# Attention b weighs its values in one piece of 512 tokens, the opening of attention a is reordered, and two stage ends lose their clearing

### What does this kernel compute?

```python
x = x + attn_a(layernorm(x), Wq, Wk, Wv, Wo)      # 16 heads, 4 KV heads, D = 128
x = x + ffn(layernorm(x), w1, w2, w3)             # ternary weights, hidden 1408
x = x + attn_b(layernorm(x), w*_codes, w*_scales, bq, bk, bv, bo)
x = x + ffn(layernorm(x), w1, w2, w3)

# attn_b, 16 heads of 128, 512 tokens a batch
q, k, v = (x @ (codes * repeat(scales, 32)) + bias  for each)
attn = softmax(einsum("bqhd,bkhd->bhqk", q, k) / sqrt(128))
out = einsum("bhqk,bkhd->bqhd", attn, v) @ Wo + bo

# attn_a: half of a causal softmax attention with rotary q, k,
# and half of a gated linear attention
o = 0.5 * softmax(causal(rope(q) @ rope(k).T * scale)) @ v + 0.5 * o_gla
S = S * exp(g_t) + k_t v_t ;  o_gla_t = softmax(q_t) @ S ;  g = log_sigmoid(k) / 16
```

### What does the change do?

- Attention b weighs all 512 tokens of a step at once, at the end of the step or, deferred, in the next step behind its query projection. From step 10 on, where a step is at least the third of its pass, a query projection is made in two halves of two of the four 128-row parts of the sum: the first half stands in the step before, where the first half of the weighing stood, the second half at the old place.
- In the first pass the statistics of four tiles move from step 1 to steps 1 and 3, with what follows from them.
- Attention a's opening: the transfer of the third batch is issued ahead of the stores; the log gates of the first keys are made one step earlier; the statistics of the third batch are all made in step -4; the first gated queries are made one step later. In every step the second pair of row sums stands at the end of the step before, and the low queries and low outputs stand ahead of the norm.
- The first FFN stage, attention b and the second FFN stage no longer clear their semaphores with a barrier each; one clearing and one barrier stand at the end of the program.

```diff
@@ -355,7 +355,7 @@
                 add(B - 1)
-        ph.over()
+        return ph
@@ -607,6 +607,7 @@
                 fetch_batch(1)
+                fetch_batch(2)
@@ -647,8 +648,8 @@
                         sp.dma_start(xt_dram[tile], f32(xs[:, u_turn[u] % RING, :])).then_inc(s_out[tile].sem, 16)
-                    if u in (("q", 0), ("q", 1)):
-                        fetch_batch(2 + u[1])
+                    if u == ("q", 1):
+                        fetch_batch(3)
                     if u[0] == "q":
@@ -1149,15 +1150,15 @@
                         turn_probs(s, 1)
-                    if r == 2:
+                    if r == 2 and k > 0:
                         log_gate(k)
...
                         gate_sums(k)
-                    if s in (0, 4):
-                        norm.deviations(ac, 2 + s // 4)
+                    if s in (-2, 4):
+                        norm.deviations(ac, 2 if s < 0 else 3)
                     for m in projected(s):
                         copy_q(m)
-                    if r == 2:
+                    if r == 2 and k > 0:
                         split_gates(k)
@@ -1204,6 +1205,9 @@
                         keep_piece(z_made[s, 1])
+                    if r == 1 and k == 0:
+                        log_gate(k)
+                        split_gates(k)
                     if r == 3:
@@ -1406,15 +1410,15 @@
                     tile = s + 7
-                    if has(s):
-                        row_sums(s, (2, 3))
-                    if 0 <= tile < TILES and tile % TPB == 0:
-                        norm.inverse(ve, tile // TPB)
-                        norm.normalise(ve, tile, x_tile(g, tile))
                     if has(s + 1):
...
                         weigh_values(s - 1)
+                    if 0 <= tile < TILES and tile % TPB == 0:
+                        norm.inverse(ve, tile // TPB)
+                        norm.normalise(ve, tile, x_tile(g, tile))
+                    if s == -1:
+                        gated_queries(0)
                     if s == S:
@@ -1426,7 +1430,8 @@
                     if r == 2:
-                        gate_of(k)
+                        if k > 0:
+                            gate_of(k)
                         max_k(k)
@@ -1481,6 +1486,10 @@
                         values(k, 1)
+                        if k == 0:
+                            gate_of(k)
+                    if s == -4:
+                        measure(range(2 * TPB, 3 * TPB))
                     if r == 2:
@@ -1489,7 +1498,8 @@
                         linear(s + 1)
-                    if has(s + 2) and r != 2:
+                        row_sums(s + 1, (2, 3))
+                    if has(s + 2) and r != 2 and s > -2:
                         gated_queries(s + 2)
@@ -1500,8 +1510,8 @@
                         measure(range(TPB, 2 * TPB))
-                    if -3 <= s < 4:
-                        measure({-3: (8,), -2: (9, 10), -1: (11,)}.get(s, (12 + s,)))
+                    if 0 <= s < TPB:
+                        measure((3 * TPB + s,))
         ph.over()
@@ -1640,6 +1650,10 @@
+        def split(s):
+
+            return s >= STEPS + 2 and s % STEPS > 1
+
         s_w0 = [ph.tally(f"w0_{n}", [()], 16) for n in range(3)]
@@ -1705,7 +1719,7 @@
             def _(pe):
-                def project(which, s):
+                def project(which, s, half=None):
                     use, (p, b, h) = (which, s), of(s)
@@ -1715,9 +1729,12 @@
                         pe.wait_ge(norm.s_lo.sem, norm.s_lo.at(b * TPB - 1))
-                    terms = [t for k in range(KC) for t in products(
+                    ks = range(KC) if half is None else range(half * KC // 2, (half + 1) * KC // 2)
+                    terms = [t for k in ks for t in products(
                         [x[:, k, h * D:(h + 1) * D] for x in w], [x[b][:, k, :] for x in xt])]
-                    matmuls(pe, bank(use)[:, :], terms).then_inc(s_pj_mm.sem)
+                    ins = matmuls(pe, bank(use)[:, :], terms, fresh=half != 1)
+                    if half != 0:
+                        ins.then_inc(s_pj_mm.sem)
@@ -1747,20 +1764,16 @@
-                def weigh_values(s, half):
+                def weigh_values(s):
                     p, b, h = of(s)
-                    toks = slice(half * TOK // 2, (half + 1) * TOK // 2)
-                    pe.wait_ge(s_t.sem, s_t.at(s, 2 * half + 1))
-                    if half == 0:
-                        pe.wait_ge(s_pj.sem, s_pj.at("v", p, b, 1))
-                        pe.wait_ge(s_olo.sem, s_olo.at(s - 2 if s < STEPS else s - 1))
-                        if p == 0 and h == 1 and b + 1 < B:
-                            pe.wait_ge(norm.s_lo.sem, norm.s_lo.at((b + 1) * TPB - 1))
+                    pe.wait_ge(s_t.sem, s_t.at(s, TPB - 1))
+                    pe.wait_ge(s_pj.sem, s_pj.at("v", p, b, 1))
+                    pe.wait_ge(s_olo.sem, s_olo.at(s - 2 if s < STEPS else s - 1))
+                    if p == 0 and h == 1 and b + 1 < B:
+                        pe.wait_ge(norm.s_lo.sem, norm.s_lo.at((b + 1) * TPB - 1))
                     terms = [y for j in range(TPB) for y in products([x[:, j, h * D:(h + 1) * D] for x in v2],
-                                                                     [x[:, j, toks] for x in pt])]
-                    ins = matmuls(pe, result(s)[:, toks], terms)
-                    if half == 1:
-                        ins.then_inc(s_pv.sem)
+                                                                     [x[:, j, :] for x in pt])]
+                    matmuls(pe, result(s)[:, :], terms).then_inc(s_pv.sem)
@@ -1792,9 +1805,9 @@
                     if s + 1 < ALL:
-                        project("q", s + 1)
+                        project("q", s + 1, 1 if split(s + 1) else None)
                     if deferred(s - 1):
-                        weigh_values(s - 1, 1)
+                        weigh_values(s - 1)
                     if h == 0 and b > 0 and not deferred(s - 1):
@@ -1809,8 +1822,8 @@
                         values(p, b)
-                    else:
-                        weigh_values(s, 0)
+                    if s + 2 < ALL and split(s + 2):
+                        project("q", s + 2, 0)
                     if ahead:
@@ -1819,12 +1832,10 @@
                         scores(s + 1, (0, 1))
-                    if late:
-                        weigh_values(s, 0)
                     if ahead:
...
                     if not deferred(s):
-                        weigh_values(s, 1)
+                        weigh_values(s)
                     if s == ALL - 1:
@@ -1904,8 +1915,6 @@
                         turn_ahead(s, 0)
-                    if s == 1:
-                        norm.deviations(ac, 2)
                     if s + 1 < ALL:
@@ -1921,6 +1930,8 @@
                         exponentials(s + 1, (0, 1))
+                    if s == 3:
+                        norm.deviations(ac, 2)
                     if ahead:
@@ -2040,9 +2051,6 @@
                         normalise_ahead(s, 2)
-                    if s == 1:
-                        for i in range(2 * TPB, 3 * TPB):
-                            norm.statistics(ve, i, x_tile(g, i + TPB))
                     if s + 1 < ALL:
@@ -2050,8 +2058,6 @@
                         normalise_ahead(s, 3)
-                    if s == 1:
-                        norm.inverse(ve, 2)
                     turn_probs(s, 2)
@@ -2064,6 +2070,9 @@
                         turn_ahead(s, 3)
+                    if s in (1, 3):
+                        for i in (2 * TPB + s - 1, 2 * TPB + s):
+                            norm.statistics(ve, i, x_tile(g, i + TPB))
                     if s in (ALL - 4, ALL - 3):
@@ -2072,6 +2081,8 @@
                         weigh_values(s)
+                    if s == 3:
+                        norm.inverse(ve, 2)
                     if s == ALL - 1:
@@ -2109,11 +2120,14 @@
                 wt = wctx.enter_context(nc.sbuf_tensor("wt_a", [P, 3 * (W_COLS - HID)], F32R))
-                ffn_phase(nc, g, "ffn1", wt, w_dram, None, pair)
-            attention_b_phase(nc, g, a, pair, w_dram)
+                parts = [ffn_phase(nc, g, "ffn1", wt, w_dram, None, pair)]
+            parts.append(attention_b_phase(nc, g, a, pair, w_dram))
         with ExitStack() as wctx:
             wt = wctx.enter_context(nc.sbuf_tensor("wt_b", [P, 3 * (W_COLS - HID)], F32R))
-            ffn_phase(nc, g, "ffn2", wt, w_dram, out)
+            parts.append(ffn_phase(nc, g, "ffn2", wt, w_dram, out))
+
+        nc.clear_and_free_semaphores([x for part in parts for x in part.sems])
+        nc.all_engine_barrier()
```

### What does the profiler show before the change?

How to read it: one execution, slowest core, us unless ns; L and a number is a source line. 1 busy time by engine, 2 the same in 40 slices (tenths; PEclk the granted TensorE clock), 3 DMA queues, 4 the chain that set the end, 5 groups by cost and what they waited for, 6 DMA issues and landing times. The chain is left out here.

```text
span 2832.9 us, 44944 instructions
## 1 busy us (share of the span) xinstructions
PE 2730.7 (96%) x15401; PEld 2335.6 (82%) x15401; DVE 1878.3 (66%) x3749; ACT 1376.2 (49%) x3345; POOL 796.1 (28%) x725
## 2 busy tenths in 40 slices
PE   6899999999999998999899999999999999999999
PEld 5788888888888887888788888888888888887887
DVE  6777777777777775445666666676766666675443
ACT  4666666666666663334344444444444444443332
POOL 3455666666666661100112010010101010000000
PEclk8999999999999999999999999999999999999999
DMA  5334232322333204100013010111111020002000
GB/s 187 111 105 132 82 134 83 118 91 83 104 99 107 90 23 140 35 1 0 1 34 81 7 38 24 23 38 23 38 23 38 14 47 1 1 12 112 16 15 30
DMA packets 94016, 165.99 MB, mean 59 GB/s; under 512 B 10160, under 2 KB 50656, under 8 KB 93792
## 3 DMA queue, kind: packets, MB, share of 16 engines
q1 hardware_dynamic: 93792, 163.12, 18.9%
HBM read 141.85 MB, written 21.23 MB: 58 GB/s over the span
## 5 line engine op out<-in xcount | busy, mean ns | idle before, releaser
L1583 POOL TENSOR_TENSOR ab_w_lo<-ab_w_raw,ab_w_hi 128x1024 fp32r<-128x1024 f32 x16 | 40.4, 2522 | 917.9 <-ACT ab_w_hi L1578 917.9
L1867 ACT ACTIVATE ab_prob<-psum,ab_ng 128x512 f32<-128x512 f32 x256 | 176.5, 689 | 227.6 <-DVE ab_ng L1960 224.4
L326 DVE TENSOR_TENSOR ffn_hid<-ffn_gate,psum 128x512 f32<-128x512 f32 x88 | 60.5, 687 | 205.6 <-PE psum L85 202.3
L1089 ACT ACTIVATE aa_prob<-psum,aa_mx 128x128 f32<-128x128 f32 (+3 forms) x256 | 132.5, 524 | 124.0 <-DVE aa_mx L1299 123.8
L1974 DVE TENSOR_TENSOR ab_pt_lo<-psum,ab_pt_hi 128x512 fp32r<-128x512 f32 x256 | 164.0, 682 | 34.9 <-ACT ab_pt_hi L1873 34.8
L699 POOL TENSOR_SCALAR aa_prob<-aa_prob,aa_ri 128x128 f32<-128x128 f32 (+3 forms) x256 | 142.7, 569 | 157.4 <-DVE aa_ri L1305 157.4
L85 PE MATMUL psum<-g_xt_hi,aa_xs 128*128 128x512 f32 x512 | 178.7, 409 | 5.3 <-DMA aa_xs<-xt_dram 2.9
L1957 DVE TENSOR_REDUCE ab_mx<-psum 128x1 f32<-128x512 f32 x256 | 175.5, 686 | 0.3 <-DVE ab_ng L1960 0.3
L1873 ACT ACTIVATE ab_pt_hi<-psum 128x512 fp32r<-128x512 f32 x256 | 138.9, 597 | 61.8 <-PE psum L1747 61.7
L85 PE MATMUL psum<-ab_xt_hi,ab_w_hi 128*128 128x512 f32 x384 | 152.0, 396 | 3.2 <-DVE ab_xt_lo L165 3.2
L85 PE MATMUL psum<-ab_xt_lo,ab_w_hi 128*128 128x512 f32 x384 | 151.7, 395 | 0.0
(11 more groups left out here) (315 smaller groups left out, 9267.4 us busy)
## 6 DMA issues: line engine op xcount, KB each, us to landing
aa_xs<-xt_dram SPq DMA_DIRECT2D x112, 512.0 KB, 4.3
aa_z_raw<-in_w SPq DMA_DIRECT2D x66, 256.0 KB, 4.0
w_dram<-g_w SPq DMA_DIRECT2D x33, 256.0 KB, 3.1
xt_dram<-aa_xs SPq DMA_DIRECT2D x16, 512.0 KB, 4.0
wt_a<-w_dram SPq DMA_DIRECT2D x6, 768.0 KB, 12.9
wt_b<-w_dram SPq DMA_DIRECT2D x6, 768.0 KB, 12.1
aa_stage<-in_Wo SPq DMA_DIRECT2D x16, 256.0 KB, 2.8
ab_w_raw<-in_wq_codes SPq DMA_DIRECT2D x8, 512.0 KB, 3.6
```

The source lines that it names most:

```text
L326: ve.tensor_tensor(hid[:, i % 2, :], gate[:, i % 2, :], x_bank(i, 1), ALU.mult).then_inc(s_hid.sem)
L1089: ac.activation(prob[:, h, 0:wide(n)], b_sc[:, h % 2, 0:wide(n)], ACT.Exp, bias=mx[:, h:h + 1], accum_out=rs[:, h:h + 1]).then_inc(s_exp.sem)
L1867: ac.activation(prob[:, t % 2, :], b_sc[t % 2][:, :], ACT.Exp, bias=ng[:, t:t + 1], scale=SCALE, accum_out=rs[:, t:t + 1]).then_inc(s_exp.sem)
```

### How long did it take before?

| | us |
|---|---|
| time, median of 3 runs (2,834.38 to 2,836.2) | 2,835.72 |
| the profiled execution's own time | 2,835.06 |
| its span | 2,832.9 |
| TensorE matmuls busy (PE) | 2,730.7 (96%) |
| weight loads (PEld, beside PE) | 2,335.6 (82%) |
| VectorE busy (DVE) | 1,878.3 (66%) |
| ScalarE busy (ACT) | 1,376.2 (49%) |
| GpSimd busy (POOL) | 796.1 (28%) |

### Did it help?

The edit cost 0.72% of the run time.

The changed kernel took 2,858.02 us (2,853.63 to 2,860.85, 4 runs) against 2,835.96 us: ratio 1.0072, 95% interval 1.0057 to 1.0088. The forecast was 2,824.5 us. The profiled execution took 2,859.14 us, its span 2,857.3 us.

The account below looks back on a forecast made before the run. TensorE was taken to set the time almost everywhere, busy for 2,730.7 of 2,832.9 us. Attention b 1, opening 5, attention a 3 and stage ends 2.5 us summed to 11.5 us, so 2,824.5 us; range 2,816 to 2,832 us.

Parts of the forecast that it names:

- Row sums a little earlier on VectorE should remove about 3 us: Attention a, steady: earlier row sums remove about 3 us of TensorE's 10.6 us (low queries) and 4.0 us (normalised probabilities) waits.
- net gain about 1 us: Attention b: longer weighing matmuls save about 3.5 us over 64 steps, less 2.5 us for places left empty.
- 0.2 us for each place left empty: Attention b: about a dozen steps (first pass, last step of each pass) without a filler lose 0.2 us each, 2.5 us together.
- The opening, 5 us: Attention a's opening: 4 us of TensorE's 6.60 us wait for low queries gained, plus 1 us for earlier gates.
- Stage ends, 2.5 us: Three TensorE gaps of 7.8 us between stages: two lose their clearing and barrier, saving about 2.5 us.
- way to the other side: VectorE waits for the third batch's transfer or the exponentials; with attention b's empty slots, near 2,842 us; slower by over 0.2%: 0.05.
- 0.7 us for a place left empty: Attention b, in the prediction's slower case: each empty slot costs 0.7 us, the kernel ending near 2,842 us.
- 0.06 us over 64 steps: Attention b: weighing a step takes 2.80 us in place of 2.86 us, put at about 3.5 us over 64 steps.

### Why was the prediction wrong?

- **"Row sums a little earlier on VectorE should remove about 3 us" of attention a's waits: this step failed, and it is the main cause of the slowdown.** Moving the second pair of row sums in front of the gating of the next queries let GpSimd normalise the probabilities while VectorE gates. The gating went from 86.7 to 98.5 us (429 to 477 ns apiece), the low queries behind it came later, and TensorE's wait for them grew from 10.6 to 16.7 us, one wait up to 2.7 us where the longest had been 1.3 us. In five stretches of 50 us (from 250, 500, 750, 850 and 1,000 us) the granted clock read 0.93 to 0.97 in place of 1.00. Attention a, from its first to its last output projection, took 17.3 us longer: 9.6 us of idle time and 7.7 us of longer matmuls. With only these row sums put back the kernel took 2,842.08 us in place of 2,858.02 us, and attention a 1,006.2 us in place of 1,023.0 us (1,005.7 us before).
- The prediction priced the move as a matter of order on one engine. It did not ask which engine the row sums release, and what that engine then runs beside. With the row sums left early but GpSimd held until the gating was over, the gating took 88.1 us and attention a 1,012.5 us: 10.5 of the 17.3 us came back.
- **Attention b, "net gain about 1 us", 0.2 us for each place left empty: mis-sized.** The gain was right in the first six steps of a pass: 0.05 to 0.1 us a step. But the sum took only the last step of each later pass for empty, where the change leaves the last two (steps 6 and 7, counted from 0) without a filler, and it took the probabilities for what TensorE would wait for. Before the next pass the half of the weighing had covered VectorE's making of the low weights. With it gone TensorE waited 1.70 us in front of the first query projection of each pass, 10.2 us in six times against 1.7 us before, and step 6 of a pass grew by 1.35 us, step 7 by 0.42 us: 1.4 us lost a middle pass. With attention b's old halves back alone the kernel took 2,843.99 us and a middle pass 149.9 us, where the changed kernel had 151.2 us.
- **The opening, 5 us: it gained nothing.** TensorE's wait of 6.60 us for the first low queries did shrink, to 1.82 us, but new waits took its place: 2.2 us for the gated queries, 1.3 us for the low probabilities, 3.4 us in front of a transpose of the norm. The first output projection came at 90.2 us after 90.9 us, and at 90.7 to 92.0 us in the four other kernels with the new opening. In the two runs with the row sums back attention a ended at 1,097.3 and 1,096.6 us, where it had ended at 1,096.6 us.
- **Stage ends, 2.5 us: too high.** TensorE's three gaps between stages, 7.8 us together, became 2.6, 1.6 and 2.0 us, 1.6 us less. The end of the program, where the clearing of three stages now stands, took 5.6 us behind the last product in place of 5.0 us, so about 1 us was gained.
- The prediction's way to the other side was VectorE waiting for the exponentials at the row sums' new place. It was not the main cause: VectorE's waits for them in front of row sums were 13.1 us before and 13.3 us after, from 130 to 1,090 us, and only 1.2 us of the latter stand directly in front of the gating. But it had a part in TensorE's longest wait for the low queries, 2.70 us near 1,084 us: 0.71 us of VectorE's wait lies ahead of the gating there. Its 0.7 us for a place left empty was nearer than the 0.2 us of the sum.
- Two slips of arithmetic in the prediction change nothing: 0.06 us over 64 steps is 3.8 us and not 3.5 us, and 2,835.72 us less 11.5 us is 2,824.2 us.
- With the row sums back, and the last two steps of each pass from the second on weighed in halves, the rest of the change was faster than before: 2,829.99 us against 2,837.47 us, 0.9975 (0.9965 to 0.9986).

### What carries over to other kernels?

An operation moved earlier also moves earlier what it releases: look up which engine waits for it, and what is then running beside that engine's work. When a filler is taken out of an engine's stream, look for the slowest thing that it covered at each of its places, the boundaries of passes above all, and not for a typical one.

### What did the runs show of the hardware?

- VectorE's gating reads two tensors in SBUF. Its 128x128 pieces in the changed kernel (min/median/max ns, first and last start):

```profile
L1288 DVE SCALAR_TENSOR_TENSOR aa_qe<-aa_qe,aa_qinv,aa_grow x256: 337/352/1459, 50.2 to 1081.9; 128x128 f32<-128x128 f32 x128
```

  The same piece takes 337 to 1,459 ns. At the step near 254 us four pieces took 3.12 us beside three instructions of GpSimd, and 2.18 us beside one in the kernel with the row sums back. The Trainium skill, page "SBUF — State Buffer", section "Who interferes with whom", says that a VectorE instruction with two SBUF inputs contends with a GpSimd instruction that reads SBUF. The trace agrees: in the changed kernel the pieces beside GpSimd's normalising alone took 455 ns on average and those beside nothing of GpSimd 344 ns, and the mean of all fell from 477 to 435 ns where the normalising was held back until the gating was over.
- A short wait of TensorE can cost more than its length, since the clock may fall behind it. In the kernel before, whose waits for the low queries lasted up to 1.3 us, every stretch of 50 us from 200 to 1,050 us read a granted clock of 1.00. In the changed kernel, in the stretches from 250, 500, 750 and 1,000 us with waits of 1.4 to 2.0 us for them, and in the stretch from 850 us with two waits of 0.9 us, the clock went to the lower of its two levels (1.2 of 2.4 GHz) for a part of the time, which took 9.5 us of full speed. The length of a wait alone does not decide it: behind the longest, 2.7 us, the clock stayed at 1.00 from 1,050 to 1,100 us, and in the run with attention b's halves back, whose attention a is the same, the stretch from 250 us read 1.00 with a wait of 1.84 us. What decides it stays open.
